# A graph attention layer: three buffers of gathered rows, and edge features on both partition halves

### What does this kernel compute?

```python
h = relu(layernorm(x))
z = concat([h[src], efeats], axis=1)
x_proj = (z @ W_proj.T + b_proj).reshape(-1, 4, 32)
e = sum(x_proj * attn_vec, axis=-1)
alpha = segment_softmax(e, dst)
h_neigh = segment_sum(x_proj * alpha[:, :, None], dst)
y = relu((h_neigh + h) @ W_out.T + b_out)
out = x + layernorm(y) * gamma + beta
```

### What was edited?

Gathered rows (`G`) and indices (`meta_sb`) get three buffers; the gather of stage s waits for the sums of stage s-3, and the indices of stage s+1 are loaded ahead of the edge features of stage s. The edge features of a stage, before 64 partitions x 3,200 columns, now lie on 128 partitions x 1,664 columns: even chunks on the lower half, odd ones on the upper, the 25th tile behind the lower ones, in three loads. The weights `we` lie on both halves. The edge matmuls of an even and an odd chunk are issued alternately, into one PSUM bank each, after the adds of all chunks before them; the attention steps of PE now come ahead of them. The loop is unrolled six times in place of four. Its core:

```diff
-UNROLL = 4
+UNROLL = 6
-        G = [work[:, q * TILES * UW:(q + 1) * TILES * UW].rearrange("p (t w) -> p t w", w=UW) for q in range(2)]
-        ef_sb = [work[0:ED, 2 * TILES * UW + q * SE:2 * TILES * UW + (q + 1) * SE] for q in range(2)]
+        G = [work[:, q * TILES * UW:(q + 1) * TILES * UW].rearrange("p (t w) -> p t w", w=UW) for q in range(3)]
+        ef_sb = [work[:, 3 * TILES * UW + q * EW:3 * TILES * UW + (q + 1) * EW] for q in range(2)]
-        meta_sb = [sb(f"meta{q}", [P, 3 * TILES], I32) for q in range(2)]
+        meta_sb = [sb(f"meta{r}", [P, 3 * TILES], I32) for r in range(3)]
-        we = sb("we", [ED, TW])
+        we = sb("we", [2 * ED, TW])
...
-                sp.dma_start(ef_sb[q], ef[bass.ds(s, 1)].rearrange("o d e -> (o d) e")).then_inc(s_ef[q], 16)
+                edges = ef[bass.ds(s, 1)].rearrange("o d e -> (o d) e")
+                paired = edges[:, 0:2 * PAIRS * CT * P].rearrange("d (g b e) -> d g b e", b=2, e=CT * P)
+                for b in range(2):
+                    sp.dma_start(ef_sb[q][b * ED:(b + 1) * ED, 0:PAIRS * CT * P].rearrange("d (g e) -> d g e", e=CT * P),
+                                 paired[:, :, b, :]).then_inc(s_ef[q], 16)
+                sp.dma_start(ef_sb[q][0:ED, PAIRS * CT * P:EW], edges[:, 2 * PAIRS * CT * P:SE]).then_inc(s_ef[q], 16)
...
-                    if not isinstance(s, int) or s >= 2:
-
-                        pool.wait_ge(s_agg, (s - 2) * TILES + chunk_tiles(c)[-1] + 1)
+                    if not isinstance(s, int) or s >= 3:
+
+                        pool.wait_ge(s_agg, (s - 3) * TILES + chunk_tiles(c)[-1] + 1)
...
-            def edge_part(s, q, turn, c):
-
-                peel = isinstance(s, int)
-                if c == 0:
-                    pe.wait_ge(s_ef[q], (turn + 1) * 16)
-                if not peel or s * CHUNKS + c >= 2:
-                    pe.wait_ge(s_add, s * CHUNKS + c - 1)
-                bank = e_ps[(q * CHUNKS + c) % 2]
-                for i, t in enumerate(chunk_tiles(c)):
-                    mm = pe.matmul(bank[:, i * TW:(i + 1) * TW], ef_sb[q][:, t * P:(t + 1) * P], we[:],
-                                   start=True, stop=True)
+            def edge_tile(q, c, i):
+
+                b, g = c % 2, c // 2
+                rows = slice(b * ED, (b + 1) * ED)
+                cols = slice((g * CT + i) * P, (g * CT + i + 1) * P)
+                return pe.matmul(e_ps[b][:, i * TW:(i + 1) * TW], ef_sb[q][rows, cols], we[rows, :], start=True, stop=True)
+
+            def edge_pair(s, q, turn, g):
+
+                if g == 0:
+                    pe.wait_ge(s_ef[q], (turn + 1) * 48)
+                if not isinstance(s, int) or s * CHUNKS + 2 * g > 0:
+                    pe.wait_ge(s_add, s * CHUNKS + 2 * g)
+                for i in range(CT):
+                    low = edge_tile(q, 2 * g, i)
+                    high = edge_tile(q, 2 * g + 1, i)
+                low.then_inc(s_e, 1)
+                high.then_inc(s_e, 1)
+
+            def edge_rest(s, q):
+
+                pe.wait_ge(s_add, s * CHUNKS + 2 * PAIRS - 1)
+                for i, t in enumerate(chunk_tiles(2 * PAIRS)):
+                    mm = edge_tile(q, 2 * PAIRS, i)
                 mm.then_inc(s_e, 1)
...
-                    if new and c + 1 < CHUNKS:
-                        edge_part(s, q, turn, c + 1)
-                    if more and c + 1 == CHUNKS:
-                        edge_part(s + 1, 1 - q, turn + q, 0)
                     if att and c in (0, 1, 2, 4, 5):
                         attention(s - 1, {0: 0, 1: 1, 2: 2, 4: 3, 5: 4}[c])
+                    if new and c % 2 and c // 2 + 1 < PAIRS:
+                        edge_pair(s, q, turn, c // 2 + 1)
+                    if new and c == 2 * PAIRS - 1:
+                        edge_rest(s, q)
+                    if more and c + 1 == CHUNKS:
+                        edge_pair(s + 1, 1 - q, turn + q, 0)
```

More of the change, by code:

```diff
@@ L34 @@
 CHUNKS = -(-TILES // CT)
+PAIRS = CHUNKS // 2
+EW = (TILES - PAIRS * CT) * P
 LAG = 6
@@ L56, in gnn_layer @@
     FULL = N // P
-    assert 3 + UNROLL <= NS <= P and NC > GRP
+    assert 4 + UNROLL <= NS <= P and NC > GRP
     NG = -(-NC // GRP)
@@ L60, in gnn_layer @@
     NT = NS * TILES
-    TURNS = (NS - 3) // UNROLL
-    LEFT = range(2 + TURNS * UNROLL, NS)
+    TURNS = (NS - 4) // UNROLL
+    LEFT = range(3 + TURNS * UNROLL, NS)
     with ExitStack() as ctx:
@@ L190, in gnn_layer @@
         s_u0 = sem("s_u0")
-        s_meta = [sem(f"s_meta{q}") for q in range(2)]
+        s_meta = [sem(f"s_meta{r}") for r in range(3)]
         s_seg_in = [sem(f"s_seg_in{q}") for q in range(2)]
@@ L195, in gnn_layer @@
         s_ef = [sem(f"s_ef{q}") for q in range(2)]
-        s_gat = [[sem(f"s_gat{q}_{c}") for c in range(CHUNKS)] for q in range(2)]
+        s_gat = [[sem(f"s_gat{r}_{c}") for c in range(CHUNKS)] for r in range(3)]
         s_e = sem("s_e")
@@ L257, in gnn_layer @@
         t_cuts = sorted(set(range(0, NG, 5)) | {NG - 1, NG})
-        WLOADS = 9
+        WLOADS = 10
         dq_v = work[:, 0:SE + 1].bitcast(I32)
@@ L298, in _, with load_meta, loads @@
                     sp.dma_start(dq_v[0:NS, :], dq).then_inc(s_dq, 16)
-            def loads(s, q):
-                peel = isinstance(s, int)
[L303 to L308, removed]
+            def load_meta(s, r):
+                if not isinstance(s, int) or s >= 3:
+                    sp.wait_ge(s_add, (s - 2) * CHUNKS)
+                    settle(sp)
+                    sp.wait_ge(s_id, (s - 2) * 2)
+                settle(sp)
+                sp.dma_start(meta_sb[r][:], meta[bass.ds(s, 1)].rearrange("o p m -> (o p) m")).then_inc(s_meta[r], 16)
+            def loads(s, q, r, more=True):
+                peel = isinstance(s, int)
+                if more:
+                    load_meta(s + 1, (r + 1) % 3)
                 if not peel or s >= 2:
@@ L335, in _ @@
             sp.wait_ge(s_segt, 1 + NBT)
-            loads(0, 0)
-            loads(1, 1)
+            load_meta(0, 0)
+            loads(0, 0, 0)
+            loads(1, 1, 1)
             sp.wait_ge(s_u0, 1)
             sp.dma_start(cols_of(neigh, 0, NC), cols_in(U, 0, NC)).then_inc(s_z, 16)
+            loads(2, 0, 2)
             with nc.Fori(0, TURNS, engines=(sp.engine,), hint_back_edge=True) as k:
                 for j in range(UNROLL):
-                    loads(k * UNROLL + 2 + j, j % 2)
+                    loads(k * UNROLL + 3 + j, (j + 1) % 2, j % 3)
             for s in LEFT:
-                loads(s, s % 2)
+                loads(s, s % 2, s % 3, more=s + 1 < NS)
             sp.wait_ge(s_agg, NT)
@@ L397, in _, with gathers @@
             pool.wait_ge(s_tout, 16 * (len(t_cuts) - 1))
-            def gathers(s, q, turn):
-                pool.wait_ge(s_meta[q], (turn + 1) * 16)
+            def gathers(s, r, turn):
+                pool.wait_ge(s_meta[r], (turn + 1) * 16)
                 for c in range(CHUNKS):
-                    if not isinstance(s, int) or s >= 2:
-                        pool.wait_ge(s_agg, (s - 2) * TILES + chunk_tiles(c)[-1] + 1)
+                    if not isinstance(s, int) or s >= 3:
+                        pool.wait_ge(s_agg, (s - 3) * TILES + chunk_tiles(c)[-1] + 1)
                     settle(pool)
                     for t in chunk_tiles(c):
-                        pool.indirect_dma_start(G[q][:, t, 0:TW], None, table,
-                                                bass.IndirectOffsetOnAxis(ap=meta_sb[q][:, t:t + 1], axis=0)
-                                                ).then_inc(s_gat[q][c], 16)
+                        pool.indirect_dma_start(G[r][:, t, 0:TW], None, table,
+                                                bass.IndirectOffsetOnAxis(ap=meta_sb[r][:, t:t + 1], axis=0)
+                                                ).then_inc(s_gat[r][c], 16)
             gathers(0, 0, 0)
             gathers(1, 1, 0)
+            gathers(2, 2, 0)
             with nc.Fori(0, TURNS, engines=(pool.engine,), hint_back_edge=True) as k:
                 for j in range(UNROLL):
-                    gathers(k * UNROLL + 2 + j, j % 2, k * (UNROLL // 2) + 1 + j // 2)
+                    gathers(k * UNROLL + 3 + j, j % 3, k * (UNROLL // 3) + 1 + j // 3)
             for s in LEFT:
-                gathers(s, s % 2, s // 2)
+                gathers(s, s % 3, s // 3)
             pool.wait_ge(s_z, 16)
@@ L436, in _ @@
             pe.matmul(ps[7][0:ED, 4:4 + HEADS], wnat[:, D:D + ED], ablk[:], start=True, stop=True)
+            pe.matmul(ps[7][ED:2 * ED, 4:4 + HEADS], wnat[:, D:D + ED], ablk[:], start=True, stop=True)
             pe.wait_ge(s_wc, 2)
@@ L549, in _, with period @@
             pe_slot = [0]
-            def period(s, q, turn, new=True, att=True, old=True, cur=True, more=True):
+            def period(s, q, r, turn, new=True, att=True, old=True, cur=True, more=True):
                 for c in range(CHUNKS):
                     if c < LAG and old:
-                        pe_slot[0] = q
```

(103 more changed lines are left out.)

7 lines of the change are left out of this document (2 added, 5 removed).

### What did one profiled run look like?

The page is one execution under the profiler, slowest core; times in us unless marked ns, Lnnn a source line. Parts: engine busy times, 40 slices in busy tenths (PEclk is TensorE's granted clock), DMA queues, the critical chain, the costliest instruction groups (busy, mean ns, idle before and its releaser), DMA issues.

```text
span 4301.3 us, 90047 instructions
## 1 busy us (share of the span) xinstructions
PE 3579.0 (83%) x21236; PEld 3116.5 (72%) x21236; DVE 3102.0 (72%) x9417; ACT 2395.6 (56%) x5081; POOL 3069.2 (71%) x3233
## 2 busy tenths in 40 slices
PE   4588888888888888888888888888888888888868
PEld 3477777777777777777777677777777777777757
DVE  6567777777777777777777777777777777777756
ACT  5255555555555555555555555555555555555535
POOL 0777777777777777777777777777777777777745
PEclk9678878888888888888888988877888788888879
DMA  5633333334334343333433334333334333343334
GB/s 131 153 79 81 86 79 83 82 80 88 79 81 86 79 88 80 84 84 79 88 80 82 85 79 87 78 77 86 81 80 87 79 82 83 80 87 80 80 114 128
DMA packets 204876, 374.57 MB, mean 87 GB/s; under 512 B 74703, under 2 KB 138848, under 8 KB 196496
## 3 DMA queue, kind: packets, MB, share of 16 engines
q0 software_dynamic: 103136, 217.83, 23.7%
q1 hardware_dynamic: 100202, 154.02, 15.3%
q10 hardware_dynamic: 1282, 0.46, 0.1%
HBM read 346.20 MB, written 25.88 MB: 87 GB/s over the span
## 4 chain that ended last, share of the span: by engine, by line
PE 45%; issue 15%; DVE 14%; DMA 13%; POOL 9%; DVEq 3%; ACT 1%; SPq 1%; POOLq 0%; ACTq 0%
PE ps L544 28%; PE ps L496 12%; DMA work<-table_dram,meta 11%; POOL work L408 9%; DVE U L866 5%; DVE ext L769 1%; DVE work L846 1%; PE ps L597 1%; DVEq L853 1%; PE ps L598 1%; DVE suf L755 1%; DVE work L716 1%; DVEq L866 1%; DVE carry L778 1%; DVE ccomp L782 1%
## 5 line engine op out<-in xcount | busy, mean ns | idle before, releaser
L408 POOL DMA_INDIRECT work<-table_dram,meta x3125 | 2954.8, 946 | 1076.0 <-issue 918.8
L544 PE MATMUL ps<-work,selmem 128*128 128x133 f32 x12500 | 2163.8, 331 | 221.4 <-DVE U L866 118.1
L544 PEld LDWEIGHTS ps<-work,selmem 128*128 128x128 f32 x12500 | 1907.2, 231 | 360.3 <-DVE U L866 275.8
L866 DVE TENSOR_TENSOR U<-U,ps 128x266 f32 x3125 | 1327.2, 425 | 594.4 <-PE ps L544 492.8
L1063 ACT ACTIVATE selmem<-selmem 128x768 f32<-128x768 f32 x1125 | 895.3, 796 | 1297.0 <-PE ps L544 1270.4
L1057 ACT ACTIVATE selmem<-iota,ncrel 128x256 f32<-128x256 f32 x3125 | 1354.6, 493 | 1.2 <-issue 1.2
L496 PE MATMUL ps<-we,work 64*128 64x132 f32 x6250 | 1181.5, 328 | 40.2 <-DVE work L716 28.1
L496 PEld LDWEIGHTS ps<-we,work 64*128 64x128 f32 x6250 | 939.5, 219 | 224.9 <-issue 99.9
L716 DVE TENSOR_TENSOR work<-work,ps 128x396 f32<-128x396 f32 x1125 | 590.1, 525 | 213.9 <-DMA work<-table_dram,meta 209.6
L846 DVE TENSOR_TENSOR work<-work,ps 128x384 f32<-128x384 f32 x1125 | 576.4, 512 | 0.0
L530 PE MATMUL ps<-r,hot 1*128 1x4 f32 x250 | 60.2, 309 | 171.7 <-DVE r L822 165.7
(11 more groups left out here) (112 smaller groups left out, 1921.8 us busy)
## 6 DMA issues: line engine op xcount, KB each, us to landing
work<-in_ef SPq DMA_DIRECT2D x125, 800.0 KB
work<-table_dram,meta POOLq DMA_INDIRECT x3125
seg<-in_seg SPq DMA_DIRECT2D x125, 50.8 KB
neigh_dram<-U SPq DMA_DIRECT2D x1, 6272.0 KB, 25.3
U<-neigh_dram SPq DMA_DIRECT2D x24, 256.0 KB, 3.2
out_h<-selmem SPq DMA_DIRECT2D x24, 256.0 KB, 2.5
table_dram<-U SPq DMA_DIRECT2D x4, 1320.0 KB, 7.1
meta<-in_meta SPq DMA_DIRECT2D x125, 37.5 KB
```

Source lines behind the costliest of these rows:

```text
L408: pool.indirect_dma_start(G[q][:, t, 0:TW], None, table, bass.IndirectOffsetOnAxis(ap=meta_sb[q][:, t:t + 1], axis=0)).then_inc(s_gat[q][c ...
L544: mm = pe.matmul(agg_ps[t % 3][:, b * UW:(b + 1) * UW], sel[cc % 3][:, t - cc * CT, b * P:(b + 1) * P], G[pe_slot[0]][:, t, :], start=True ...
L866: dve.tensor_tensor(two, two, agg_ps[t % 3][:, 0:2 * UW], ALU.add).then_inc(s_acc, 1)
```

### How long did it take before?

| | |
|---|---|
| time, median of 3 | 4306.51 us (4302.7 to 4316.34) |
| profiled execution, its time / its span | 4303.38 us / 4301.3 us |
| PE / PEld / DVE / ACT / POOL busy | 83% / 72% / 72% / 56% / 71% |
| mean granted TensorE clock | 0.826 of full speed |
| DMA | 374.57 MB, 87 GB/s |
| chain that ended last | PE 45%, issue 15%, DVE 14%, DMA 13%, POOL 9% |

### What was predicted before the run?

POOL's gathers were taken to set the pace, at 98% of their floor; 4306 - 56 = 4250 us, with the coupling of PE and DVE probably eating a quarter of the gain, gave 4262 us, range 4238 to 4335 us.

### What happened to the run time?

Slower: a run takes 0.76% more time than it did.

The changed kernel takes 4338.61 us (median of 8 runs, 4326.09 to 4352.03) against 4303.05 us before (median of 8, 4296.67 to 4316.34). The ratio is 1.0076, with a 95% interval of 1.0052 to 1.0099: slower by three quarters of a per cent. The profiled execution took 4345.08 us, with a span of 4343.3 us, 42.0 us more than the 4301.3 us of before. PE is busy 69% in place of 83%, DVE 71%, POOL 71%, and the mean granted clock is 0.864 in place of 0.826.

What follows compares the result with a forecast made beforehand.

Steps and rivals of the forecast that it cites:

- What it foresaw of the third buffer: POOL's gathers waiting for sums two stages back: 149.9 us in 314 places, of which 56 us are real and recoverable.
- the lead should remove most: DVE's waits for gathers, 209.6 us or 1.7 us a stage: mostly removed, but turned into other idle time while POOL limits.
- Its condition that the two halves of the array overlap: Edge matmuls on PE: if the halves overlap, a pair costs about one of 0.94 or 1.69 us, else two.
- the price of the coupling: PE and DVE loop, pairs waiting for the add just before: 0 to 1.5 us on 30.1 us a stage.
- POOL's floor: Gathers on POOL, 1.25 us start to start: 31.25 us a stage, 3906 us in all, which no buffer moves.
- The count: Edge pairs: four times a stage PE, DVE, pair, sums and accumulation follow one another.
- The way to the other side that it named: PE and DVE loop reaches 32.2 us a stage, kernel about 4355 us; slower by over 0.3% had chance 0.27.
- its two conditions: Edge matmuls on PE: either the halves do not overlap or the clock falls, bringing the loop to 32.2 us.

### Why was the prediction wrong?

The forecast was 4262 us, in a range of 4238 to 4335 us, a gain; measured were 4338.61 us against 4303.05 us, a loss. (A stage is 25 tiles of 128 edges in nine chunks; POOL gathers table rows, PE makes the edge products and the sums by node, DVE adds and accumulates.)

What it foresaw of the third buffer was right. POOL's gathers could not go faster than 31.25 us a stage, the forecast said, they took 31.8 us, and a further stage of lead would give back about 56 us. With three buffers, the split loads and the edge matmuls as before, the kernel took 4254.6 us, 48 us less than before; the gathers came to 31.3 us a stage (799 in 1000 us), and the last accumulation ended the loop 59.3 us earlier (4068.8 against 4128.1 us), of which the output stage behind it took 10.8 us back. Of the 209.6 us in which DVE waited for gathers it said that the lead should remove most, only to turn into other idle time while POOL is the limit. In that kernel 186.5 us were left, still as waits for gathers.

Its condition that the two halves of the array overlap was met: a pair of six tiles, 12 records, takes 0.95 us at the better clock, as long as the 6 records of three tiles before (0.94 us). The Trainium skill says so in "TensorE: Matmul & The Clock Gate", section "Part 3: Packing small matmuls — row/col tiling": matmuls whose operands start on different row groups run at the same time. This trace agrees: busy time of the edge matmuls fell from 1181.5 to 642.7 us.

The step that failed is the price of the coupling. The prediction saw that a pair fills both PSUM banks of the edge products and must wait for the add just done, took 30.1 us a stage for PE and DVE without waits for gathers, put 0 to 1.5 us on it, and so ended near POOL's floor. Measured from the last add of a stage to that of the next, the changed kernel takes 32.0 us, with 0.2 us of waits for gathers (25.6 us in all); the kernel before took 31.8 us, with 1.7 us (209.6 us in all). Without these waits that is 31.8 us in place of 30.1 us, so the coupling, with the new order in it, is about 1.7 us, above the top of that span. (Taken from the kernel with three buffers and the old edge matmuls, whose 31.3 us hold 1.5 us of waits for gathers, it is 2.0 us.) PE and DVE passed POOL as the slower part, and all that the buffer gave was lost, with 35.6 us more. The count was short as well: five waits a stage, not four, since the 25th tile has one of its own.

The main cause of the slowdown is this: the edge matmuls no longer fill time in which PE would wait anyway, but begin only when DVE has finished the add just before, and DVE then waits for edge matmuls and sums in a row. PE's idle time ahead of edge matmuls until an add is done rose from 28.1 to 353.8 us, DVE's waits for sums from 492.8 to 739.9 us, 247.1 us more, while its waits for gathers fell by 184.0 us. Undoing pairs and order together gave 4254.6 us, 84.0 us less than the changed kernel. Putting only that wait into the undone kernel, with no pairs and no new order, made it 5091.9 us: there it stands ahead of each of nine chunks, and the mean granted clock fell to 0.801 besides. The pairs need the new order, in which PE's small matmuls for the softmax (its attention steps) come ahead of the edge matmuls: with the pair ahead of them the kernel took 4444.8 us, while the new order without pairs took 4390.2 us. So the 84.0 us are those of the wait and the order together, and are no sum of single prices; how they divide stays open, since no run kept the pairs and gave them a wait less strict. The Trainium skill warns of the spot in "TensorEngine Tiling (Array Packing)", section "Restrictions and Gotchas" (row tiling increases PSUM pressure, since different row tiles write to different banks): here the pair took both banks that the edge products had, and with them their lead of one chunk; the 353.8 us above are this trace's number for it.

The way to the other side that it named, PE and DVE slower than POOL, is the one that came, but through neither of its two conditions: the halves overlapped, and the mean granted clock rose from 0.826 to 0.864.

A second term stood at nothing in the sum: the output stage behind the loop, the same code in both kernels, took 13 of the 42.0 us between the two profiled executions, and 13 us less would have put the time inside the range, though still on the slower side. Its length goes with the clock granted in it. In the eight traces of this case it took 173.2 us (before) and 175.5 us (the change with the gathers two stages deep) at a mean granted clock of 0.84, 181.0 us (the new order without pairs) at 0.81, and 184.0 to 186.2 us (the others) at 0.79 to 0.80; PE is busy in it for 134.2 us before and 143.3 us in the changed kernel. All six longer ones let the gathers run three stages ahead. Why the clock is lower there, no run shows.

### What carries over to other kernels?

Where an engine works through its instructions in order, put independent work ahead of the ones that wait: here the edge matmuls behind PE's attention steps instead of ahead of them cost 135.6 us (4254.6 to 4390.2 us). Before matmuls are packed into pairs, look at how many PSUM banks their products have and how far ahead of the consumer they run: here packing took the second bank and turned hidden work into a chain, and with 538.8 us less of PE's busy time in edge matmuls the stage still grew from 31.8 to 32.0 us. Measure the parts of a change apart, for here one part was worth 48 us and the other took 84.0 us.

### What did the runs show of the hardware that was not expected?

PE's granted clock rose when PE did less: 83% busy at 0.826 before, 69% busy at 0.864 after. In the stage of the changed kernel shown here the lower level (1.2 GHz; a granted clock of 0.50 from 2022 us on) comes at the end of PE's long wait for the rescaling factors, and the higher (2.4 GHz; 1.00 again by 2030 us) returns in the dense stretch that follows:

```profile
2022.12 0.58 PE L559 MATMUL ps<-r,hot 1*128 1x4 f32 x2 [2.51 <-DVE r L854]
...
2022.63 1.69 PE L508 MATMUL ps<-we,work 64*128 64x132 f32 x12
...
2024.26 5.18 PE L573 MATMUL ps<-work,selmem 128*128 128x133 f32 x24
...
2030.08 1.70 PE L573 MATMUL ps<-work,selmem 128*128 128x133 f32 x12 [0.22 <-DVE work L878]
```

The wait ahead of the matmul at 2022.12 was 2.51 us; the pair then takes 1.69 us in place of 0.95 us, and 24 records of sums 5.18 us, where 12 records take 1.70 us at 2030.08. The mean granted clock is 0.71 between 2023 and 2033 us. Between 2008 and 2016 us, with a wait of PE of 2.28 us for the carries, it is 1.00; a stage later it falls to 0.50 in a wait of only 2.26 us for the rescaling factors. So the length of the one wait does not decide it, and what does, no run here shows.

With PE on the path, the time follows the clock from run to run: over the eight runs of the changed kernel from 4352.0 us at 0.856 to 4326.1 us at 0.869. The kernel with three buffers and the old edge matmuls, where POOL is the limit, stayed within 4252.9 to 4256.2 us at 0.827 to 0.832, but four runs in so narrow a span of the clock do not show that it would not follow. The kernel before does: over the 21 runs beside the experiments it goes from 4320.3 us at 0.814 to 4278.6 us at 0.830, so PE seems to have been on its path too (45% of the chain that ended last), though its gathers were close to POOL's floor.

Two halves of the array overlap even where three tiles of one half are issued ahead of three of the other: 1.27 us for the 12 records, against 0.95 us in turns and twice 0.94 us for two chunks one after the other.
